# Mixing by half tiles into two PSUM banks, choosing the candidates ahead of the permutation, and a new order of calls

## The chip, the cores and the metric

The kernel runs on 1 core of one Trainium2 chip. The metric is the device time of one execution in microseconds (us). Times of instructions come from one profiled execution of the same program. The engines are called TensorE (PE in the rows; PEld is its weight load), VectorE (DVE), ScalarE (ACT), GpSimd (POOL) and SyncE (SP). Everything is in f32.

## What is computed

A batch of 512 samples, each with 256 dense features and 26 categorical ids. Cut to what matters:

```
e   = [tbl_f[ids[:, f]] for f in 26 tables]           # 512 x 26 x 64, gathered rows
x   = layer_norm(dense @ Wd.T)                        # 512 x 128
y   = layer_norm(e @ Ws.T)                            # 512 x 26 x 128
y   = layer_norm(einsum('bne,pn->bep', y, Wsi))       # 26 -> 32, mixes the tables
T   = concat(x, y.swapaxes(1, 2))                     # 512 x 33 x 128
Z   = T @ T.T per sample, lower triangle              # 512 x 528
z   = (layer_norm(Z @ Wl.T) * mask)[:, :384]          # the "link"
h   = relu([z, dense] @ W_top1 + b_top1)              # 512 wide
h   = relu(h @ W_top2 + b_top2)                       # 256 wide
out = h @ W_top3
```

## The kernel before

The batch is cut in four quarters of 128 samples, and each quarter in units of 16 pairs of samples (two halves of 64 samples run side by side); the last quarter ends with two units of 8. That makes 17 units, n = 0 to 16. The gathered rows of a unit stand in 3 or 4 "pairs" of tiles of 128 rows, and pairs are worked off in 32 strips of one or two, r = 0 to 31.

GpSimd does nothing but the 104 gathers (L374), two for a pair, one after the other, and waits for nobody after the start. For a strip, TensorE transposes the rows (`stage_t`, L490) and multiplies them by the Gram matrix of `Ws` (`stage_u`, L499), VectorE sums the squares, ScalarE takes the root and scales the rows (`scale1`, L974).

For a unit, in a chain from engine to engine:

- `stage_m` (L511) mixes the 26 tables of each sample into 32: one matmul for each tile of 128 rows, into one bank `pM`. Since 26 does not divide 128, a tile touches 5 or 6 samples, and its matmul has 32 columns for each.
- `copy_m` (ScalarE), then `stage_p` (L523): two matmuls of 64 rows, one for each half, into the two banks `pA`, then the layer norm (`affine2`, `square2`, `sum2`, `root2`, `invert2`, `norm2`).
- `stage_z` (L538): the products of each sample's 32 vectors, 128 x 34 each, in column groups of 32, into `pZ`.
- `copy_cross` (ScalarE, L1002) copies all 34 rows of the products to `crossed`.

Then, for a part of 32 samples (four to a quarter, 16 in all), `permute` (L551, 16 matmuls with slices of the unit matrix) turns the products so that pairs lie on partitions, into bank `pX`. `copy_lower` (ScalarE, L1009 to L1012) writes the lower half of each pair of candidates to `pairsT`, and `copy_upper` (VectorE, L1503) overwrites the chosen places with the upper half. For the first three quarters `link` (L566, L568), `transpose_z`, `top1` (L657) and `top2` (L665) follow for a whole quarter. The last quarter is done part by part: `link_part` (L609), `turn_u`, `sum_u`, `top1_part` (L628), `turn_h1`, `top2_part` (L641). `dense_parts` (L597) computes the dense share of the last quarter's first layer, once for each of the four parts. `idle_products` (L437) are products of zeros.

The order of the calls on each engine is written out by hand, strip by strip, and every engine works its list off in order; semaphores say what each call waits for. Of the 8 banks of PSUM, one each is `pT`, `pM`, `pZ`, `pX`, `pL`, `pW`, and two are `pA`.

## Time and profile before

| | |
|---|---|
| median of 3 runs | 182.36 us (182.29 to 182.61) |
| the profiled execution | 182.07 us, its span 180.3 us |
| TensorE busy | 167.0 us (93%) |
| VectorE, ScalarE, GpSimd busy | 120.2, 110.6, 103.0 us |
| mean granted TensorE clock | 0.991 of full |
| data moved | 8.75 MB, mostly in the first 50 us |

The span runs from the first to the last instruction; 1.8 us of the profiled execution's time lie around it. Rows below are of that execution. A matmul in f32 is issued as two matmul instructions, a transpose as one. The length of a TensorE row is that of overlapping instructions; what a call costs the engine is better read from its start and the next call's start, here called its pitch.

### The profile page before, as it was taken

Reading aid. Unit: us, or ns where it says so; the run is one execution under the profiler, and the core shown is the slowest. Engines: PE = TensorE matmul, PEld = TensorE weight load, DVE = VectorE, ACT = ScalarE, POOL = GpSimd, SP = SyncE. Lnnn points to the kernel's source line nnn. Section 1 sums busy time; section 2 is a strip of 40 time slices with the busy share of each in tenths; the row PEclk is TensorE's granted clock in tenths of the full one; section 3 lists DMA queues with packets and bytes.
Section 4 is the critical chain, followed back from the end, with each engine's and each line's share of the span. In section 5 each row is a group of like instructions: output and inputs, shape, how many; then the busy total and the mean of one; then the engine's idle time right before and its main releaser. Section 6 shows DMA issues by size and latency. Waiting matters only on the chain.

```text
span 180.3 us, 6629 instructions
## 1 busy us (share of the span) xinstructions
PE 167.0 (93%) x2678; PEld 119.6 (66%) x2678; DVE 120.2 (67%) x302; ACT 110.6 (61%) x355; POOL 103.0 (57%) x108
## 2 busy tenths in 40 slices
PE   6999899979999989999999999998999999999773
PEld 3484554649896966456967565696765787887552
DVE  3869767821965736587988767959847568777321
ACT  3112535794742368579868577984855885967430
POOL 2777777777777777777777777777774000000000
PEclk9999999999999999999999999999999999999996
DMA  4665535531111011111111111111111000000000
GB/s 109 176 185 153 159 76 177 153 105 33 30 26 32 22 25 33 29 24 29 28 32 26 32 23 33 22 31 27 25 33 22 4 0 4 4 5 4 5 4 1
DMA packets 8821, 8.75 MB, mean 49 GB/s; under 512 B 4477, under 2 KB 5559, under 8 KB 8791
## 3 DMA queue, kind: packets, MB, share of 16 engines
q1 hardware_dynamic: 5319, 4.86, 9.3%
q0 software_dynamic: 3328, 3.41, 9.1%
q8 instruction: 21, 0.34, 0.8%
q14 instruction: 9, 0.07, 0.1%
q10 hardware_dynamic: 144, 0.05, 0.1%
HBM read 8.32 MB, written 0.00 MB: 46 GB/s over the span
## 4 chain that ended last, share of the span: by engine, by line
PE 62%; ACT 19%; DVE 10%; issue 7%; ACTq 0%; DVEq 0%
PE pM L511 9%; PE pA L523 7%; PE pW L597 7%; ACT embs L974 7%; PE pZ L538 5%; PE pW L657 5%; PE pT L499 4%; PE pX L551 4%; PE pX L431 3%; PE pL L585 3%; ACT sq L988 3%; PE pT L490 3%; ACT crossed L1002 2%; DVE ss L1477 2%; PE pL L609 2%
## 5 line engine op out<-in xcount | busy, mean ns | idle before, releaser
L374 POOL DMA_INDIRECT emb<-in_tables,rows_sb x104 | 102.8, 989 | 34.4 <-issue 31.4
L974 ACT ACTIVATE embs<-emb,rstd 128x64 f32<-128x64 f32 x104 | 27.5, 336 | 3.1 <-DVE rstd L1457 2.7
L1467 DVE SCALAR_TENSOR_TENSOR y<-pA,gs_sb,shift 128x1024 f32<-128x1024 f32 (+1 forms) x17 | 20.6, 1214 | 8.2 <-PE pA L523 8.1
L1477 DVE TENSOR_REDUCE ss<-sq 128x32 f32<-128x1024 f32 (+1 forms) x17 | 19.6, 1151 | 6.5 <-ACT sq L988 6.4
L511 PE MATMUL pM<-mix_sb,embs 128*128 128x192 f32 (+4 forms) x130 | 21.4, 307 | 1.4 <-ACT embs L974 1.1
L1441 DVE TENSOR_TENSOR prod<-pT,emb 128x256 f32<-128x256 f32 (+1 forms) x32 | 11.8, 370 | 15.8 <-PE pT L499 15.6
L511 PEld LDWEIGHTS pM<-mix_sb,embs 128*128 128x128 f32 x130 | 19.2, 191 | 3.4 <-ACT embs L974 3.1
L1493 DVE TENSOR_TENSOR tx<-y,rstd 128x512 f32<-128x512 f32 (+1 forms) x34 | 20.8, 654 | 0.3
L499 PEld LDWEIGHTS pT<-gram,embT 128*128 128x128 f32 x104 | 14.6, 190 | 9.4 <-ACT embT L955 7.3
L499 PE MATMUL pT<-gram,embT 128*128 128x128 f32 x104 | 18.6, 292 | 1.0 <-ACT embT L955 0.7
L523 PE MATMUL pA<-m_sb,ws_sb 64*128 64x512 f32 (+1 forms) x68 | 18.3, 616 | 0.1
L988 ACT ACTIVATE sq<-y 128x1024 f32<-128x1024 f32 (+1 forms) x17 | 17.0, 1000 | 2.4 <-DVE y L1467 2.3
L955 ACT ACTIVATE embT<-pT 128x256 f32<-128x256 f32 (+1 forms) x32 | 10.8, 338 | 12.1 <-PE pT L490 12.0
L538 PE MATMUL pZ<-tx 128*32 128x34 f32 x1024 | 14.3, 199 | 0.6 <-issue 0.5
L538 PEld LDWEIGHTS pZ<-tx 128*32 128x32 f32 x1024 | 12.1, 109 | 3.9 <-issue 1.7
L1002 ACT ACTIVATE crossed<-pZ 128x272 f32<-128x272 f32 (+1 forms) x17 | 10.4, 610 | 6.7 <-PE pZ L538 6.5
L961 ACT ACTIVATE std<-ss,eps 128x4 f32<-128x4 f32 (+1 forms) x32 | 8.8, 288 | 7.7 <-DVE ss L1449 7.7
L982 ACT ACTIVATE m_sb<-pM 128x512 f32<-128x512 f32 (+1 forms) x17 | 9.7, 571 | 5.3 <-PE pM L511 5.1
L490 PE MATMUL pT<-eye_sb,emb 128*128 128x128 f32 x52 | 11.6, 285 | 0.9 <-DMA emb<-in_tables,rows_sb 0.8
L551 PE MATMUL pX<-crossed,eye_sb 128*32 128x64 f32 (+1 forms) x512 | 11.3, 225 | 0.9 <-ACT crossed L1002 0.8
L1449 DVE TENSOR_REDUCE ss<-prod 128x4 f32<-128x256 f32 (+1 forms) x32 | 11.6, 365 | 0.8
L490 PEld LDWEIGHTS pT<-eye_sb,emb 128*128 128x128 f32 x52 | 6.7, 144 | 8.1 <-issue 5.8
(126 smaller groups left out, 263.0 us busy)
## 6 DMA issues: line engine op xcount, KB each, us to landing
emb<-in_tables,rows_sb POOLq DMA_INDIRECT x104, 2.4
w_sb<-in_w SPq DMA_DIRECT2D x5, 256.0 KB, 3.1
wl_sb<-in_wl SPq DMA_DIRECT2D x4, 256.0 KB, 3.6
dense_sb<-in_dense SPq DMA_DIRECT2D x1, 512.0 KB
w_sb<-in_w SPq DMA_DIRECT2D x1, 512.0 KB
fold_sb<-in_fold SPq DMA_DIRECT2D x1, 256.0 KB
wsi_sb<-in_wsi SPq DMA_DIRECT2D x1, 208.0 KB, 2.4
wd_sb<-in_wd SPq DMA_DIRECT2D x1, 128.0 KB
```

Of the source, the lines that this page charges most:

```text
L374: pool.indirect_dma_start(emb[:, q, pair, D_SPARSE * half:D_SPARSE * (half + 1)], None, tables[:, :], bass.IndirectOffsetOnAxis(rows_sb[:, ...
L490: mm = pe.transpose(pT[:, P * (k - lo):P * (k - lo + 1)], emb[:, UNITS[n].q, k, :], eye_sb[:, :])
L499: mm = pe.matmul(pT[:, 2 * P + P * k:2 * P + P * (k + 1)], embT[:, r % 2, P * k:P * (k + 1)], gram[:, :], start=True, stop=True)
L511: mm = pe.matmul(pM[:, PROJ * first:PROJ * (first + count)], embs[:, u.q % 2, t, :], mix_sb[:, col:col + count, :].rearrange("p b c -> p ( ...
L523: mm = pe.matmul(pA[:, 512 * half:512 * half + w], ws_sb[rows, :], m_sb[rows, n % 2, 0:w], start=True, stop=True)
L538: mm = pe.matmul(pZ[rows, at:at + CROSS], tx[:, first + i, 1:1 + PROJ], tx[:, first + i, :], start=True, stop=True)
L551: mm = pe.matmul(pX[PROJ * j:PROJ * (j + 1), PG * (PERM * b4 + lo):PG * (PERM * b4 + hi)], eye_sb[:, PROJ * b4:PROJ * (b4 + 1)], crossed[: ...
L974: a = act.activation(embs[:, q % 2, k, cols], emb[:, q, k, cols], ACT.Copy, scale=rstd1[:, r % 2, at:at + 1])
L988: act.activation(sq2[:, n % 2, 0:w], y2[:, n % 2, 0:w], ACT.Square).then_inc(squared2, 1)
L1467: dve.scalar_tensor_tensor(y2[:, n % 2, 0:2 * u.size].rearrange("e (h b) c -> e h (b c)", h=2), pA[:, :].rearrange("e (h w) -> e h w", h=2 ...
L1477: dve.tensor_reduce(ss2[:, n % 2, 0:w], sq2[:, n % 2, 0:w], AX.X, ALU.add).then_inc(summed2, 1)
L1493: v = dve.tensor_tensor(tx[:, first + lo:first + hi, 1:1 + PROJ], y2[:, n % 2, lo:hi], rstd2[:, n % 2, lo:hi, None].broadcast_to([E, hi - ...
```

## The change

- **Mix by half tiles.** Each tile of 128 rows is now two tiers of 64 rows, each with other samples (`TIERS`, `TP`). `stage_m` issues a matmul of 64 rows for each tier, into a bank of its own. A half tile touches 2 to 4 samples of a tier, so a full unit has 352 columns per tier, where it had 608 columns of 128 rows; the number of matmuls doubles from 65 to 130 over the kernel. The host lays out rows, samples and `owner` to match.
- **Choose ahead of the permutation.** `copy_cross` copies 5 of 8 candidates for each of four lanes (20 values of 34 for each product), `choose` (VectorE, new, once per unit) overwrites the chosen places of `crossed` from `pZ`, and `permute` moves 32 or 40 columns a matmul instead of 64 or 72. `copy_pairs` (ScalarE) then does what `copy_lower` did; `copy_upper` is gone.
- **Banks.** The second bank of `pM` is taken from `pX`. `permute` writes into `pZ`, behind the products; so `stage_z` now waits for the unit before to be chosen and for every earlier part to be copied out.
- **`dense_parts`** loops over k outside and over the four column groups inside; before it was the other way round. The 20 matmuls of 128 columns are the same.
- **Order.** The lists of calls of TensorE, ScalarE and VectorE are rewritten. `idle_products` go from 15 to 21.

```diff
             def stage_m(n):
...
                 for t, first, count, col in segments:
-                    mm = pe.matmul(
-                        pM[:, PROJ * first:PROJ * (first + count)], embs[:, u.q % 2, t, :],
-                        mix_sb[:, col:col + count, :].rearrange("p b c -> p (b c)"),
-                        start=t == segments[0][0], stop=t == segments[-1][0], skip_group_check=True)
+                    for tier in range(TIERS):
+                        rows = slice(TP * tier, TP * (tier + 1))
+                        at = 512 * tier + PROJ * first
+                        mm = pe.matmul(
+                            pM[:, at:at + PROJ * count], embs[rows, u.q % 2, t, :],
+                            mix_sb[rows, col:col + count, :].rearrange("p b c -> p (b c)"),
+                            start=t == segments[0][0], stop=t == segments[-1][0], skip_group_check=True)
...
             def stage_z(n):
...
-                after(pe, cross_copied, n)
+                after(pe, cross_chosen, n)
+                after(pe, pairs_ready, parts_before(n))
...
             def dense_parts(r):
...
-                for c in range(K1):
-                    cols = slice(P * c, P * (c + 1))
-                    for k in range(KTOP):
-                        lhsT = bl_rep[:, k, :] if k < KZ else dense_sb[:, k - KZ, LAST * QB + PB * r:LAST * QB + PB * (r + 1)]
-                        mm = pe.matmul(pW[PB * c:PB * (c + 1), P * r:P * (r + 1)], lhsT, w1_sb[:, k, cols],
+                for k in range(KTOP):
+                    lhsT = bl_rep[:, k, :] if k < KZ else dense_sb[:, k - KZ, LAST * QB + PB * r:LAST * QB + PB * (r + 1)]
+                    for c in range(K1):
+                        mm = pe.matmul(pW[PB * c:PB * (c + 1), P * r:P * (r + 1)], lhsT, w1_sb[:, k, P * c:P * (c + 1)],
                                        start=k == 0, stop=k == KTOP - 1, skip_group_check=True)
...
             def copy_cross(n):
...
-                act.activation(crossed[:, u.q % 2, :, u.groups].rearrange("p c g -> p g c"),
-                               pZ[:, 0:CROSS * u.size // 2].rearrange("p (g c) -> p g c", c=CROSS),
-                               ACT.Copy).then_inc(cross_copied, 1)
+                act.activation(*candidates(n, 0, 0), ACT.Copy).then_inc(cross_copied, 1)
...
-            def copy_upper(part):
-                q, r = divmod(part, PARTS)
-                if part == 0:
+            def choose(n):
+
+                if n == 0:
                     dve.wait_ge(upper_in, 16)
-                dve.wait_ge(lower_ready, part + 1)
-                dve.copy_predicated(
-                    part_columns(q, r, 0, PAIR_TILES),
-                    upper_sb[:, None, :, None].broadcast_to([P, BLOCK, PAIR_TILES, PG]),
-                    permuted_slots(1 + PAIR_TILES, 1 + LANE_Q)).then_inc(upper_ready, 1)
+                dve.wait_ge(cross_copied, n + 1)
+                kept, crosses = candidates(n, 1 + PAIR_TILES, 1)
+                dve.copy_predicated(kept, upper_sb[:, None, :, :].broadcast_to([P, *kept.shape[1:]]),
+                                    crosses).then_inc(cross_chosen, 1)
```

The first place where the order matters is TensorE's list from strip 30 to strip 31, the last two. Before, in these rows, L490 and L499 are `stage_t` and `stage_u`, L511 `stage_m(14)`, L657 the last quarter of `top1(2)`, L523 `stage_p(14)`.

```order
L490 MATMUL pT<-eye_sb,emb 128x128 x2
L511 MATMUL pM<-mix_sb,embs 128x96
L511 MATMUL pM<-mix_sb,embs 128x192 x2
L511 MATMUL pM<-mix_sb,embs 128x128
L657 MATMUL pW<-hz,w_sb 128x128 x3
L499 MATMUL pT<-gram,embT 128x128 x2
L523 MATMUL pA<-m_sb,ws_sb 128x512 x2
L490 MATMUL pT<-eye_sb,emb 128x128
```

What followed strip 31 before, behind `permute(12)`: L499 `stage_u(31)`, L665 `top2(2)`, L609 `link_part(0)`, L538 `stage_z(13)`, L622 `turn_u(0)`, L511 the first matmul of `stage_m(15)`.

```order
L499 MATMUL pT<-gram,embT 128x128
L665 MATMUL pW<-w_sb,h 128x256 x4
L609 MATMUL pL<-wx,pairsT 32x128 x4
L609 MATMUL pL<-wl_sb,pairsT 32x128 x16
L538 MATMUL pZ<-tx 32x34 x32
L622 MATMUL pW<-eye_sb,u_sb 128x128
L511 MATMUL pM<-mix_sb,embs 128x64
```

After, from strip 30: L509 is `stage_t`, L630 `link_part(0)`, L518 `stage_u`, L533 `stage_m(14)`, L686 `top2(2)`, L545 `stage_p(14)`, L643 `turn_u(0)`.

```order
L509 MATMUL pT<-eye_sb,emb 128x128 x2
L630 MATMUL pL<-wx,pairsT 32x128 x4
L630 MATMUL pL<-wl_sb,pairsT 32x128 x16
L518 MATMUL pT<-gram,embT 128x128 x2
L533 MATMUL pM<-mix_sb,embs 128x64 x2
L533 MATMUL pM<-mix_sb,embs 128x96 x2
L533 MATMUL pM<-mix_sb,embs 128x128 x2
L533 MATMUL pM<-mix_sb,embs 128x64 x2
L686 MATMUL pW<-w_sb,h 128x256 x4
L545 MATMUL pA<-m_sb,ws_sb 128x512 x2
L509 MATMUL pT<-eye_sb,emb 128x128
L643 MATMUL pW<-eye_sb,u_sb 128x128
```

`link_part(0)` and `top2(2)` have moved from behind strip 31 to between strips 30 and 31, and the last piece of `top1` and `permute(12)` stand ahead of strip 30 now.

The second place is TensorE's list around the last two units, with the semaphores that each call waits for. Before: L628 is `top1_part(1)`, L538 `stage_z(15)` and then `stage_z(16)`, L634 `turn_h1(1)`, L609 `link_part(2)`, L641 `top2_part(1)`.

```order
L538 MATMUL pZ<-tx 32x34 [waits cross_copied,x_placed,t_ready]
L538 MATMUL pZ<-tx 32x34 x15
L634 MATMUL pW<-eye_sb,h_part 128x128 [waits h1_added]
L609 MATMUL pL<-wx,pairsT 32x128 [waits upper_ready,u_rooted,hz_ready]
L609 MATMUL pL<-wx,pairsT 32x128 x3
L609 MATMUL pL<-wl_sb,pairsT 32x128 x16
L641 MATMUL pW<-w_sb,h1T 32x64 [waits h1T_ready]
L641 MATMUL pW<-w_sb,h1T 32x64 x15
L538 MATMUL pZ<-tx 32x34 [waits cross_copied,x_placed,t_ready]
L538 MATMUL pZ<-tx 32x34 x15
L622 MATMUL pW<-eye_sb,u_sb 128x128 [waits pW_free,u_copied]
L617 MATMUL pL<-uss,same_sb 128x1 [waits u_squared,u_copied]
```

After: L662 is `top2_part(1)`, L561 `stage_z(15)` and `stage_z(16)`, L638 `sum_u(2)`, L643 `turn_u(2)`, L649 `top1_part(2)`, L574 the start of `permute(15)`.

```order
L662 MATMUL pW<-w_sb,h1T 32x64 [waits h1T_ready]
L662 MATMUL pW<-w_sb,h1T 32x64 x15
L561 MATMUL pZ<-tx 32x34 [waits cross_chosen,pairs_ready,x_placed,t_ready]
L561 MATMUL pZ<-tx 32x34 x15
L638 MATMUL pL<-uss,same_sb 128x1 [waits u_squared,u_copied]
L643 MATMUL pW<-eye_sb,u_sb 128x128 [waits pW_free,u_copied]
L561 MATMUL pZ<-tx 32x34 [waits cross_chosen,pairs_ready,x_placed,t_ready]
L561 MATMUL pZ<-tx 32x34 x15
L649 MATMUL pW<-w_sb,uT 32x128 [waits uT_ready]
L649 MATMUL pW<-w_sb,uT 32x128 x11
L574 MATMUL pZ<-crossed,eye_sb 32x40 [waits cross_chosen]
L574 MATMUL pZ<-crossed,eye_sb 32x32 x2
```

`stage_z(15)` has moved behind `link_part(2)` and `top2_part(1)`. It waits for `pairs_ready`, which ScalarE raises at the end of `copy_pairs(14)`, and `stage_z(16)` waits for `cross_chosen`, which VectorE raises with `choose(15)`.

## Rows read from the trace of the kernel before

**Rows 1.** Page of the profile: busy times and the 40 slices of the span.

```profile
PE 167.0 (93%) x2678; PEld 119.6 (66%) x2678; DVE 120.2 (67%) x302; ACT 110.6 (61%) x355; POOL 103.0 (57%) x108
POOL 2777777777777777777777777777774000000000
PEclk9999999999999999999999999999999999999996
```

**Rows 2.** The gathers' line: nanoseconds of one, us from issue to landing.

```profile
L374 POOL DMA_INDIRECT emb<-in_tables,rows_sb x104: 940/944/1707, 3.5 to 136.7; - x104
...
DMA to landing us min/median/max: 2.3/2.4/4.1
```

**Rows 3.** Timeline rows of GpSimd and TensorE: start, length, idle before.

```profile
33.69 1.19 POOL L374 DMA_INDIRECT emb<-in_tables,rows_sb  x1 [0.30 <-issue]
...
37.72 0.44 PE L490 MATMUL pT<-eye_sb,emb 128*128 128x128 f32 x2 [0.76 <-DMA emb<-in_tables,rows_sb]
...
134.23 0.94 POOL L374 DMA_INDIRECT emb<-in_tables,rows_sb  x1 [0.30 <-issue]
```

**Rows 4.** Chain that ended last: start, length, matmul instructions of one call.

```profile
40.18 3.26 PE pW L597 x40
...
171.16 1.23 PE pL L609 x40
```

**Rows 5.** TensorE timeline after 138 us; next start minus start is the pitch.

```profile
138.35 1.88 PE L568 MATMUL pL<-wl_sb,pairsT 128*128 128x512 f32 x4
140.07 0.61 PE L499 MATMUL pT<-gram,embT 128*128 128x128 f32 x4
...
142.19 0.77 PE L538 MATMUL pZ<-tx 128*32 128x34 f32 x64
142.89 0.55 PE L576 MATMUL pL<-eye_sb,zn 128*128 128x128 f32 x3
...
143.59 1.13 PE L523 MATMUL pA<-m_sb,ws_sb 64*128 64x512 f32 x4
144.68 2.27 PE L657 MATMUL pW<-hz,w_sb 128*128 128x128 f32 x18
...
146.79 0.38 PE L490 MATMUL pT<-eye_sb,emb 128*128 128x128 f32 x2
147.01 1.26 PE L511 MATMUL pM<-mix_sb,embs 128*128 128x96 f32 x8
148.11 0.83 PE L657 MATMUL pW<-hz,w_sb 128*128 128x128 f32 x6
...
150.38 0.33 PE L490 MATMUL pT<-eye_sb,emb 128*128 128x128 f32 x1
150.63 0.71 PE L551 MATMUL pX<-crossed,eye_sb 128*32 128x72 f32 x32
151.27 0.49 PE L499 MATMUL pT<-gram,embT 128*128 128x128 f32 x2
```

**Rows 6.** Three stretches: busy us (instructions), granted clock, DMA share.

```profile
137.40:146.80 9.40, 9.26 (x114) 6.49 (x113) 5.95 (x14) 8.20 (x29) 0.26 (x1) 1.00 0.02 5
146.80:171.10 24.30, 22.59 (x644) 18.37 (x642) 17.13 (x45) 16.62 (x62) 0.00 (x0) 1.00 0.02 4
171.10:180.30 9.20, 4.80 (x135) 3.74 (x134) 1.59 (x9) 1.88 (x9) 0.00 (x0) 0.82 0.02 2
```

**Rows 7.** Groups by line and form: busy us, mean ns, idle before.

```profile
L1002 ACT ACTIVATE crossed<-pZ 128x272 f32<-128x272 f32 x15 | 9.6, 637 | 5.5 <-PE pZ L538 5.3
...
L1503 DVE COPY_PREDICATED pairsT<-upper_sb,pX 128x128 f32<-128x128 int32 x16 | 4.7, 291 | 3.1 <-ACT pairsT L1012 2.8
L1009 ACT ACTIVATE pairsT<-pX 128x128 f32<-128x128 f32 x16 | 4.3, 270 | 2.2 <-PE pX L551 2.2
...
L1012 ACT ACTIVATE pairsT<-pX 32x32 f32<-32x32 f32 x16 | 3.0, 189 | 0.2
...
L1002 ACT ACTIVATE crossed<-pZ 128x136 f32<-128x136 f32 x2 | 0.8, 405 | 1.1 <-PE pZ L538 1.1
```

More of the change, by code:

```diff
@@ L47, in mix_blocks @@
     for t in range(HALF_TILES):
-        first, last = t * P // N_SPARSE, (t * P + P - 1) // N_SPARSE
+        first, last = t * TP // N_SPARSE, (t * TP + TP - 1) // N_SPARSE
         out.append((first, last + 1, col))
@@ L77, in segments @@
         for t, (first, end, col) in enumerate(MIX):
[L78 removed]
+            at, to = self.at // TIERS, (self.at + self.size) // TIERS
+            lo, hi = max(first, at), min(end, to)
             if lo < hi:
[L80 removed]
+                out.append((t, lo - at, hi - lo, col + lo - first))
         return out
@@ L711, in _ @@
-            stage_m(1)
+            idle_products(2, 1)
+            stage_p(1)
+            stage_t(6)
+            idle_products(2, 1)
+            stage_u(6)
             stage_z(0)
-            stage_t(6)
-            stage_p(1)
-            stage_u(6)
+            stage_m(2)
+            stage_t(7)
+            stage_u(7)
+            stage_p(2)
             dense_parts(0)
-            stage_t(7)
-            stage_m(2)
-            stage_u(7)
             permute(0)
-            stage_p(2)
@@ L724, in _ @@
             dense_parts(1)
             stage_t(8)
+            stage_z(1)
+            stage_u(8)
             stage_m(3)
-            stage_u(8)
+            idle_products(4, 1)
+            stage_p(3)
+            permute(1)
+            stage_t(9)
             dense_parts(2)
-            stage_p(3)
-            stage_z(1)
-            stage_t(9)
             idle_products(4, 1)
-            permute(1)
+            stage_z(2)
             stage_u(9)
             dense_parts(3)
-            stage_z(2)
@@ L759, in _ @@
+            link(0, 1, 2)
+            stage_u(12)
+            link(0, 2, 3)
+            link(0, 3, 4)
             stage_t(13)
+            stage_m(5)
+            stage_u(13)
+            stage_z(4)
             stage_p(5)
-            stage_u(13)
-            link(0, 1, 2)
-            link(0, 2, 3)
+            idle_products(6, 1)
             stage_t(14)
-            link(0, 3, 4)
+            idle_products(6, 1)
             stage_u(14)
             stage_m(6)
+            transpose_z(0)
@@ L782, in _ @@
             stage_m(7)
+            stage_t(16)
+            stage_z(5)
             stage_u(16)
-            stage_z(5)
             stage_p(7)
+            idle_products(8, 1)
+            permute(5)
+            idle_products(8, 1)
             stage_t(17)
-            permute(5)
+            idle_products(8, 1)
             stage_u(17)
@@ L791, in _ @@
             top2(0)
+            permute(6)
             stage_t(18)
-            permute(6)
+            stage_m(8)
             stage_u(18)
-            stage_m(8)
             stage_z(7)
+            stage_p(8)
             stage_t(19)
-            stage_p(8)
             permute(7)
             stage_u(19)
-            idle_products(9, 1)
             link(1, -1, 0)
+            link(1, 0, 1)
+            link(1, 1, 2)
             stage_t(20)
-            link(1, 0, 1)
+            link(1, 2, 3)
             stage_u(20)
@@ L905, in _ @@
             top2_part(1)
+            stage_z(15)
+            sum_u(2)
+            turn_u(2)
             stage_z(16)
-            turn_u(2)
-            sum_u(2)
+            top1_part(2)
             permute(15)
-            top1_part(2)
             turn_h1(2)
```

561 lines of the change are left out of this document (284 added, 277 removed).

## The prediction

> **What bounds the kernel now.** I read the page first: TensorE is busy 167.0 of 180.3 us, and its clock stands at full speed in every slice but the last [rows 1]. GpSimd's line shows something else: it works at the same pace until three quarters of the span and then stops. Its own line says why [rows 2]: 104 gathers, each 944 ns at the median, the first at 3.5 us and the last at 136.7 us, so one every (136.7 - 3.5) / 103 = 1.29 us, landed 2.4 us after issue at the median. It waits for nobody, so no order of TensorE's calls brings the last rows earlier than about 139 us.
>
> So there are two clocks: the gathers' and TensorE's. In the timeline, at strip 6, TensorE still waits for rows: the gather was issued at 33.69, and the transposes start at 37.72 after 0.76 us of idle, 1.6 us behind a median landing at 36.1 [rows 3]. At strip 30 the last gather is issued at 134.23 [rows 3], lands at 136.6, and the transposes start at 146.79 [rows 5]: TensorE is 10.2 us behind. In between lie the four `dense_parts`, 3.26 us each in the chain [rows 4]. From strip 30 on TensorE has 22.59 us of work in 24.30 us up to `link_part(3)` at about 171.1, and then 9.2 us of a chain of small steps, 4.80 us of it TensorE's [rows 6].
>
> A gain therefore has two places: the 10.2 us of lag, of which no more can be had than there is, and the work behind strip 30.
>
> **What the change costs and saves on TensorE.**
>
> *Dense parts.* `dense_parts` and `link_part` both issue 20 matmuls of 128 columns in column groups of 32, 40 instructions. With the group in the outer loop the call takes 3.26 us, with the group in the inner loop 1.23 us [rows 4]. The new loop has the second form: 4 x 2.03 = 8.1 us saved, all ahead of 62 us.
>
> *Mix.* `stage_m` now costs 1.10 us (147.01 to 148.11) for 608 columns. Matmuls of 64 rows in two banks are in the trace already: `stage_p`, two of 512 columns, has a pitch of 1.09 us, where two of 512 columns with 128 rows have 1.72 [rows 5]. Halved, 1.72 is 0.86; so the two run side by side, with 0.2 us for entry and exit. By these rows the new mix is 352 columns x 1.68 ns + 0.2 = 0.79 us, say 0.84 with short matmuls that do not hide their weights: 0.26 us less. Fifteen full units give 3.9 us, the two half ones (192 and 160 columns for 320 and 288) perhaps 0.1 us each: 4.1 us. The bounds: no side-by-side run at all gives 704 columns x 1.68 + 0.2 = 1.38 us, 0.28 us more than now per unit; no cost of entry gives 0.5 us less.
>
> The 0.2 us is a place where a rule speaks against the change. The Trainium skill, "TensorEngine Tiling (Array Packing)", section Key Properties, says that a change of tiling mode drains the engine, while tiles of one mode work independently. The trace agrees with both halves, by the pitch of 1.09 us. By the rule's drain alone, taken as twice 0.2 us around each mix, the saving would shrink to 0.1 us a unit; by its independence alone it would be 0.5.
>
> *Permute.* 16 matmuls of 64 or 72 columns have a pitch of 0.64 us (150.63 to 151.27); `stage_z`, 32 matmuls of 34 columns in the same form, has 0.70 us [rows 5]. Sixteen of 32 or 40 should take half of that and a little: 0.45 us. 16 x 0.19 = 3.0 us saved.
>
> *Idle products.* Six more of 256 columns at 0.43 us (half of 0.86) are 2.6 us, placed where strips are waited for.
>
> Together TensorE's work falls by 8.1 + 4.1 + 3.0 - 2.6 = 12.6 us, to some 154 us.
>
> **What it moves to the other engines.** `copy_cross` copies 160 values where it copied 272; between the rows for 136 (405 ns) and 272 (637 ns) [rows 7] that is 0.45 us, so ScalarE gains 0.19 us per unit. `choose` on 160 values is near the 291 ns of 128 values [rows 7], 0.35 us, 17 times for 16. Both are small. What matters is the place: `pZ` was free once `copy_cross` was done, and is now held until `choose`, and for the next part until `copy_pairs`. The bare loop is `stage_z` 0.70, copy 0.45, choose 0.35, permute 0.45, and `copy_pairs` 0.27 + 0.19 and a smaller one, 0.63 in all [rows 5, 7]: 2.6 us, some 4 with handovers. A unit's rows take 26 x 1.29 x 4 / 16 = 8.4 us to gather on the mean, so this hides in the first 130 us except where four units are worked off in a row.
>
> **The sum.** Savings ahead of strip 30 are 8.1 us and about 14 mixes and 12 permutations, 3.6 + 2.3 us: 14.0 us against a lag of 10.2. So TensorE meets the gathers well before strip 30, the extra idle products change nothing, and the gather's landing decides. I take strip 30 at 136.6 + 0.8 = 137.4 us, the 0.8 for the work of strip 29 queued ahead of it (`top1(2)` and `stage_p(13)` nearly fill the 5 us between the two). That is 9.4 us earlier than 146.8.
>
> From strip 30 to `link_part(3)` it was 24.3 us [rows 6]. Out of this go `permute(12)` 0.64 and the last piece of `top1` 0.7, which now stand ahead of strip 30; half of a us on three mixes (0.26, 0.1, 0.1); and 0.6 on three permutations, 1.9 us together. The rest of the list is the same work in another order. In come the two small `stage_z` of the end: from `stage_z(15)` to `link_part(3)` the new loop runs z 0.4, copy 0.4, choose 0.2, z 0.4, copy 0.4, choose 0.2, permute 0.45, `copy_pairs` 0.63, that is 3.1 us and seven handovers, 3.6; TensorE's own work there is 2.8 us. That adds 0.8. The old idle of 1.7 us stays as it is. So 24.3 - 1.9 + 0.8 = 23.2 us, and `link_part(3)` starts at 137.4 + 23.2 = 160.6. The last 9.2 us are unchanged: a span of 169.8, 10.5 us less. The profiled execution had 182.07 for a span of 180.3, 1.8 more, and lies 0.3 under the median of 182.36. **Forecast: 171.6 us**, 5.9% less.
>
> **The rivals.**
>
> *A: the lag is not all taken back, or the tail fills with waits.* ScalarE is busy 8.20 of 9.40 and 16.62 of 24.30 us in the stretches before and after strip 30 [rows 6]; with TensorE's queue shorter, its lists become the limit: each of the four parts needs copies for `turn_u`, `copy_pairs`, and the norms of three units. If the last stretch takes its old 24.3 us plus 2 us of waits, and strip 30 comes 2 us later, the time is 171.6 + 3.1 + 2 = 176.7. For it: the loop on `pZ`. Against: ScalarE's sum still leaves a third of the tail. Chance 0.24 for 174 to 181.
>
> *B: the tail shrinks more.* If side-by-side units and parts overlap as the work allows, TensorE's idle of 1.7 us in it goes too and the 0.8 for the loop does not come: 171.6 - 2.5 = 169.1. Chance 0.10 for under 169.5.
>
> *C: slower, by the clock.* Only the last stretch, where TensorE works 4.80 of 9.20 us, has a lower granted clock, 0.82; all else is 1.00 [rows 1, 6]. With 14 us less work ahead of strip 30 TensorE idles more. If the clock fell to its lower level, 1.2 of 2.4 GHz, in the gathered part, 10 us of gathers would hold some 8.5 us of work that takes 17: 7 us of lag for each 10 us. To be slower than before, 11 us must be lost: the lower level would have to hold for about 16 us. Against: the stretch from 0 to 40 us has idle too, and the clock holds. The Trainium skill, "TensorE: Matmul & The Clock Gate", section HAM oscillation, tells of gaps in TensorE's work that bring the lower level again and again; no row of before shows it ahead of 171 us. Chance 0.06.
>
> *D: no change.* The gathers do not bound, or the savings are eaten one for one: 0.02.
>
> **How the numbers follow.** The likeliest case, 169.5 to 174 us, has 0.58. The range takes in most of B and of A, the mix at its worse bound in the tail (some 1 us), and leaves out C and A's far end: 168.8 to 176.8 us. Two executions of this kernel differ by about 0.2%, so that is the bound for "same". Faster holds all of the main case, A and B: 0.92; same 0.02; slower 0.06.
>
> **What would show it.** In the profile after: `dense_parts` at about 1.2 us a call; `stage_m` at a pitch of 0.8 to 0.9; `permute` at 0.45; TensorE busy near 154 us; the gathers' line unchanged, ending at 137 to 138; strip 30's transposes at 137 to 138, with a wait for the gather at some strips after 60 us; `link_part(3)` near 161; a clock of 1.00 up to there. Wrong would be: strip 30 later than 140, waits of `stage_z` for `choose` or `copy_pairs` of over 1 us, a stretch with a lower clock, or `stage_m` at 1.3 us.

## The result and the profile after

The changed kernel took 181.16 us at the median of 20 runs (180.00 to 183.36), the kernel before 182.20 us (181.09 to 182.84) beside it: ratio 0.9953, 95% interval 0.9931 to 0.9976. That is 1.0 us less, half a per cent, where 10.8 us less were forecast, and outside the range. The profiled execution took 183.36 us, the longest of the 20, with a mean granted clock of 0.960 where the other 19 had 0.967 to 0.985, so it spent more time at the lower level than a typical run.

The page of the changed kernel, where [rows 1] gave that of before:

```profile
PE 163.7 (90%) x2820; PEld 111.2 (61%) x2820; DVE 124.3 (68%) x303; ACT 109.8 (60%) x355; POOL 102.1 (56%) x108
...
POOL 2777777777777777777777777777771000000000
PEclk9999999999999999999999999998559999999995
```

There is a hole in the clock near 126 to 136 us. TensorE's busy time fell by 3.3 us only, but 9.5 us of it lie in that hole, at half speed. Counted at full speed they are 4.7, so the work itself fell by some 8.0 us, still not by 12.6. The gathers ran as they did in [rows 2]:

```profile
L392 POOL DMA_INDIRECT emb<-in_tables,rows_sb x104: 940/944/1445, 3.5 to 135.9; - x104
```

Six stretches of the changed kernel (length, busy us and instructions of PE, PEld, DVE, ACT, POOL, then granted clock, DMA share, GB/s), the last two to be held against the last two of [rows 6]:

```profile
80.00:120.00 40.00, 37.77 (x694) 26.51 (x693) 32.44 (x69) 28.94 (x93) 30.83 (x31) 1.00 0.16 28
120.00:130.00 10.00, 7.40 (x192) 5.92 (x191) 7.01 (x14) 5.65 (x19) 7.56 (x9) 0.80 0.16 28
130.00:140.00 10.00, 10.00 (x61) 5.03 (x57) 4.78 (x10) 4.70 (x15) 5.31 (x6) 0.69 0.13 23
140.00:147.70 7.70, 7.70 (x152) 6.30 (x151) 4.80 (x11) 6.44 (x23) 0.00 (x0) 1.00 0.01 2
147.70:171.70 24.00, 21.19 (x624) 16.31 (x622) 18.16 (x45) 15.62 (x59) 0.00 (x0) 1.00 0.02 4
171.70:181.60 9.90, 5.36 (x134) 4.20 (x134) 1.59 (x9) 1.77 (x9) 0.00 (x0) 0.77 0.01 2
```

A granted clock of 0.80 over one 10 us and 0.69 over the next is 4.0 and 6.2 us at the lower of the two levels (1.2 of 2.4 GHz): 10.2 us in all. In the second stretch TensorE is busy for all 10.00 us and issues 61 matmul instructions; the first, a quarter idle, held 192 (other calls, so the two numbers are no exact measure of the speed).

TensorE's timeline of the changed kernel just ahead of that (start, length, idle before):

```profile
122.44 0.44 PE L509 MATMUL pT<-eye_sb,emb 128*128 128x128 f32 x2
123.56 0.71 PE L518 MATMUL pT<-gram,embT 128*128 128x128 f32 x4 [0.68 <-ACT embT L981]
124.70 0.49 PE L574 MATMUL pZ<-crossed,eye_sb 128*32 128x40 f32 x32 [0.44 <-DVE crossed L1530]
126.68 1.13 PE L561 MATMUL pZ<-tx 128*32 128x34 f32 x64 [1.48 <-DVE tx L1519]
127.75 0.69 PE L509 MATMUL pT<-eye_sb,emb 128*128 128x128 f32 x2
```

Three waits, 2.6 us of idle in the 4.2 us from strip 25 to `stage_z(11)`, the longest for `norm2(11)`; the lower level begins within the last of them, at 125.9 us. The Trainium skill, "TensorE: Matmul & The Clock Gate", section HAM oscillation, tells of single waits for data, longer than any of these, that bring the lower level again and again. The trace agrees in kind, with the two stretches at 0.80 and 0.69, but here the longest wait was 1.48 us.

VectorE in the same place, between strip 25 and `norm2(11)`:

```profile
121.84 0.42 DVE L1546 TENSOR_TENSOR h_sum<-pW,b_rep 128x256 f32<-128x256 f32 x1 [0.54 <-PE pW L686]
...
122.65 1.22 DVE L1503 TENSOR_REDUCE ss<-sq 128x32 f32<-128x1024 f32 x1
123.79 0.86 DVE L1530 COPY_PREDICATED crossed<-upper_sb,pZ 128x160 f32<-128x160 int32 x1
...
125.35 1.28 DVE L1519 TENSOR_TENSOR tx<-y,rstd 128x512 f32<-128x512 f32 x2
```

`choose` takes 0.86 us in this queue, ahead of the `norm2` that TensorE waits for. It is the same in the groups by form, here with `copy_cross`, which answers to [rows 7] (busy us, mean ns, idle before):

```profile
L1530 DVE COPY_PREDICATED crossed<-upper_sb,pZ 128x160 f32<-128x160 int32 x15 | 13.0, 864 | 7.5 <-ACT crossed L1030 7.5
L1030 ACT ACTIVATE crossed<-pZ 128x160 f32<-128x160 f32 x15 | 6.6, 442 | 2.9 <-PE pZ L561 2.9
L1530 DVE COPY_PREDICATED crossed<-upper_sb,pZ 128x80 f32<-128x80 int32 x2 | 1.0, 510 | 0.7 <-ACT crossed L1030 0.7
```

The waits of the changed kernel around the new chain (us in total, times, longest):

```profile
DVE crossed L1530 <- ACT crossed L1030: 8.2, 9, 2.1
PEld pZ L574 <- DVE crossed L1530: 6.6, 11, 1.2
PE pZ L574 <- DVE crossed L1530: 2.5, 5, 1.0
PEld pZ L561 <- DVE tx L1519: 2.4, 3, 1.6
PE pZ L561 <- DVE tx L1519: 1.8, 2, 1.5
```

Then the timeline of TensorE where [rows 5] was read, at the full clock, with the weight loads of the mix:

```profile
140.07 1.11 PE L533 MATMUL pM<-mix_sb,embs 64*128 64x64 f32 x16
141.11 0.71 PE L518 MATMUL pT<-gram,embT 128*128 128x128 f32 x4
...
144.52 0.50 PE L574 MATMUL pZ<-crossed,eye_sb 128*32 128x40 f32 x32
144.94 2.94 PE L678 MATMUL pW<-hz,w_sb 128*128 128x128 f32 x24
...
147.72 0.38 PE L509 MATMUL pT<-eye_sb,emb 128*128 128x128 f32 x2
```

```profile
140.07 0.97 PEld L533 LDWEIGHTS pM<-mix_sb,embs 64*128 64x128 f32 x16 [0.17 <-issue]
```

The pitch of this `stage_m` is 141.11 - 140.07 = 1.04 us. The call of unit 14 that [rows 5] show had 1.10, one of the shortest of before: over the full units the mean was 1.17 us (15 calls, 1.09 to 1.29), and it is 1.04 now (13 calls without a wait and at the full clock, 1.01 to 1.07). The pitch of `permute` is 0.42 where it was 0.64; and the dense parts in the chain take 1.23 and 1.14 us, where [rows 4] had 3.26:

```profile
44.27 1.23 PE pW L618 x40
...
45.81 1.14 PE pW L618 x40
```

How far TensorE is behind the gathers shows best as the time from the issue of a strip's last gather to the strip's transposes, both read from the timelines:

| | strip 8 | strip 16 | strip 26 | strip 30 | strips 8 to 26, us | gathers 8 to 26, us |
|---|---|---|---|---|---|---|
| before | 8.5 | 11.3 | 12.5 | 12.6 | 81.3 | 77.3 |
| after | 6.9 | 9.0 | 10.0 | 14.3 | 80.9 | 77.7 |
| e1_dense_only | 5.1 | 4.0 | 4.6 | 4.8 | 77.8 | 78.2 |
| e2_choose_inner | 6.6 | 8.6 | 8.0 | 12.2 | 78.9 | 77.6 |
| e4_dense_back | 10.6 | 16.9 | 17.9 | 21.9 | 84.3 | 77.0 |
| e6_fill | 6.0 | 8.5 | 7.2 | 9.0 | 78.9 | 77.6 |

From strip 8 to strip 26 the changed kernel took 80.9 us, 0.4 us less than before, although the mixes and permutations there were to save over 4 us. It went at the pace of its own lists and waits, not of the gathers. Held against e1, the changed kernel is 1.5 us later at strip 8 (46.88 for 45.35), 4.6 at strip 16 (82.82 for 78.18), still 4.6 at strip 26 (127.75 for 123.11), and 8.8 at strip 30. So the loss has two places: the strips up to 16, and the four strips from 26 to 30, where the clock is low.

### The profile page after: what moved, and what is told of

It is laid out like the page before. It is cut to its first block, busy times and chain, and to the rows that moved or that the text cites. A ratio compares the mean times of both kernels' runs of the same rounds, so it can differ in the third digit from the quotient of the medians.

```text
span 181.6 us, 6915 instructions
## 1 busy us (share of the span) xinstructions
PE 163.7 (90%) x2820; PEld 111.2 (61%) x2820; DVE 124.3 (68%) x303; ACT 109.8 (60%) x355; POOL 102.1 (56%) x108
## 4 chain that ended last, share of the span: by engine, by line
PE 58%; POOL 12%; DVE 9%; issue 8%; ACT 7%; DMA 4%; ACTq 0%; DVEq 0%
POOL emb L392 12%; PE pM L533 8%; PE pT L518 6%; PE pA L545 6%; PE pZ L561 6%; PE pL L590 5%; PE pW L678 5%; PE pZ L574 4%; PE pT L509 3%; DVE crossed L1530 3%; DMA emb<-in_tables,rows_sb 3%; PE pW L686 3%; PE pL L630 3%; PE pL L588 2%; ACT embs L1000 2%
## 5 line engine op out<-in xcount | busy, mean ns | idle before, releaser
L518 PE MATMUL pT<-gram,embT 128*128 128x128 f32 x104 | 20.0, 307 | 1.7 <-ACT embT L981 1.4
L518 PEld LDWEIGHTS pT<-gram,embT 128*128 128x128 f32 x104 | 15.1, 197 | 9.9 <-ACT embT L981 6.9
L533 PE MATMUL pM<-mix_sb,embs 64*128 64x96 f32 (+3 forms) x260 | 19.0, 287 | 0.7 <-ACT embs L1000 0.6
L1530 DVE COPY_PREDICATED crossed<-upper_sb,pZ 128x160 f32<-128x160 int32 (+1 forms) x17 | 14.0, 822 | 8.2 <-ACT crossed L1030 8.2
L545 PE MATMUL pA<-m_sb,ws_sb 64*128 64x512 f32 (+1 forms) x68 | 19.3, 645 | 0.2 <-ACT m_sb L1008 0.2
L533 PEld LDWEIGHTS pM<-mix_sb,embs 64*128 64x128 f32 x260 | 16.6, 196 | 3.8 <-ACT embs L1000 2.5
L561 PE MATMUL pZ<-tx 128*32 128x34 f32 x1024 | 13.8, 202 | 2.4 <-DVE tx L1519 1.8
L561 PEld LDWEIGHTS pZ<-tx 128*32 128x32 f32 x1024 | 11.7, 112 | 5.8 <-issue 2.5
L455 PE MATMUL pM<-zeros 128*128 128x256 f32 x42 | 12.4, 397 | 1.1 <-ACT m_sb L1008 1.1
L509 PE MATMUL pT<-eye_sb,emb 128*128 128x128 f32 x52 | 12.5, 304 | 0.1
L509 PEld LDWEIGHTS pT<-eye_sb,emb 128*128 128x128 f32 x52 | 6.4, 144 | 9.7 <-issue 7.5
```

The costliest lines, as they stand in the source:

```text
L509: mm = pe.transpose(pT[:, P * (k - lo):P * (k - lo + 1)], emb[:, UNITS[n].q, k, :], eye_sb[:, :])
L518: mm = pe.matmul(pT[:, 2 * P + P * k:2 * P + P * (k + 1)], embT[:, r % 2, P * k:P * (k + 1)], gram[:, :], start=True, stop=True)
L533: mm = pe.matmul(pM[:, at:at + PROJ * count], embs[rows, u.q % 2, t, :], mix_sb[rows, col:col + count, :].rearrange("p b c -> p (b c)"), s ...
L545: mm = pe.matmul(pA[:, 512 * half:512 * half + w], ws_sb[rows, :], m_sb[rows, n % 2, 0:w], start=True, stop=True)
L561: mm = pe.matmul(pZ[rows, at:at + CROSS], tx[:, first + i, 1:1 + PROJ], tx[:, first + i, :], start=True, stop=True)
L1530: dve.copy_predicated(kept, upper_sb[:, None, :, :].broadcast_to([P, *kept.shape[1:]]), crosses).then_inc(cross_chosen, 1)
```

## The experiments

All ratios are to the kernel before on the same chip, run beside it; its medians were 181.7 to 181.8 us. One hundredth of ratio is 1.8 us.

**e1_dense_only.** The kernel before with nothing of the change but the turned loops.

```diff
-                for c in range(K1):
-                    cols = slice(P * c, P * (c + 1))
-                    for k in range(KTOP):
+                for k in range(KTOP):
...
+                    for c in range(K1):
```

> The kernel before with the loops of dense_parts turned, nothing else. Theory 1 (the lag of TensorE behind the gathers can be taken back, and what took the gain in the whole change are its other parts): 8.1 us less work ahead of 62 us, strip 30 near 139 to 140 us instead of 146.8, the time 174 to 176 us, faster than the whole change. Theory 2 (work taken out early is given back as waits or as a lower clock ahead of strip 30): strip 30 at 144 or later, the time 179 to 182 us, and a stretch of lower clock or waits for gathers and handovers where the work was.

Measured: 174.64 us (173.93 to 175.61), ratio 0.9623 (0.9584 to 0.9662). This one edit of the five gives 6.9 us, nearly seven times what the whole change gives. Its timeline shows strip 30:

```profile
138.90 0.38 PE L490 MATMUL pT<-eye_sb,emb 128*128 128x128 f32 x2
```

Strip 30 stands at 138.90 us, 7.9 us earlier than before and 4.8 us behind the issue of its last gather, and the lag does not grow after strip 8. Work taken out ahead of 62 us arrives at strip 30 nearly whole: that part of the forecast was right. It is not shown that the gathers then decide. Among e1's waits between 50 and 140 us none is for a gather, and TensorE is busy:

```profile
70.00:100.00 30.00, 29.28 (x512) 21.10 (x511) 24.34 (x52) 23.88 (x75) 22.68 (x25) 1.00 0.15 28
```

TensorE's own list takes about as long there as the gathers do. In the kernel before it did so too, 11 to 13 us behind, from strip 10 on. So the rest of the change costs 3.3 hundredths, some 6 us, and the question is what does.

**e4_dense_back.** The changed kernel with the old dense loops, the diff of e1 the other way round.

> The changed kernel with the loops of dense_parts as before (3.26 us a call instead of 1.23). Theory 1 (TensorE's work ahead of strip 30 counts): strip 30 comes later and the time rises by 2 to 6 us, to 183 to 187. Theory 2 (the early work stands beside waits and is given back): the time rises by less than 1.5 us, and the clock between 120 and 137 us holds at full, because TensorE idles less.

Measured: 189.65 us (188.46 to 190.76), ratio 1.0418 (1.0368 to 1.0467), 8.4 us above the changed kernel by the ratios and more than either theory had. Four times 2.03 is 8.1: in the changed kernel each microsecond put on TensorE ahead of 62 us comes out whole at the end. A kernel that waited for its gathers would have hidden a part. Without the dense loops the change is 4% slower than before.

**e2_choose_inner.** The changed kernel with the axes of `choose` in another order: the same 160 values, but with the groups, which stand side by side in `crossed`, innermost.

```diff
-                dve.copy_predicated(kept, upper_sb[:, None, :, :].broadcast_to([P, *kept.shape[1:]]),
+                kept, crosses = (x.rearrange("p g j t -> p j t g") for x in (kept, crosses))
+                dve.copy_predicated(kept, upper_sb[:, :, :, None].broadcast_to([P, *kept.shape[1:]]),
```

> The changed kernel with the axes of choose in another order, the eight groups innermost, same elements. Theory 1 (the 866 ns of choose come from its stepped output, and stand in the chain from stage_z to permute and in VectorE's list): choose falls to 300 to 450 ns, 0.4 to 0.5 us less in each unit's chain, and the time falls by 1 to 3 us. Rival (choose costs what its PSUM source or its mask costs): choose stays over 700 ns and the time stays. A third outcome, choose shorter and the time the same, would say that VectorE has room and the handovers, not the length, hold the chain.

Its groups by form:

```profile
L1531 DVE COPY_PREDICATED crossed<-upper_sb,pZ 128x160 f32<-128x160 int32 x15 | 4.9, 325 | 8.0 <-ACT crossed L1030 8.0
L1531 DVE COPY_PREDICATED crossed<-upper_sb,pZ 128x80 f32<-128x80 int32 x2 | 0.5, 247 | 0.4 <-ACT crossed L1030 0.3
```

Measured: 178.80 us (177.97 to 179.62), ratio 0.9837 (0.9797 to 0.9878): 2.1 us less than the changed kernel. The strips from 8 to 26 take 78.9 us instead of 80.9, and TensorE's own wait for `choose` ahead of `permute` falls from 2.5 us in all to 0.5. So the length of `choose` was on the path, where the forecast had it hidden. The gap of strip 25 it does not explain. With `choose` at 325 ns the longest wait there is not shorter, and the lower level follows it, from 126.0 to 132.8 us:

```profile
124.61 0.97 PE L561 MATMUL pZ<-tx 128*32 128x34 f32 x64 [1.82 <-DVE tx L1519]
```

**e3_full_tiles.** The changed kernel with tiles of 128 rows (608 columns a unit), all else as changed, the second bank kept.

```diff
-TIERS = 2
+TIERS = 1
...
-        pM = bank("pM", TIERS)
+        pM = bank("pM", 2)
```

> The changed kernel with TIERS = 1: the mix by full tiles of 128 rows into one bank again, all else as changed. Theory 1 (the sixteen weight loads of a mix follow each other, so that the half tiles save only 0.06 us a unit): stage_m at 1.10 us, the time within 0.5% of the changed kernel. Rival (the half tiles do save what the halved columns promise, 0.26 us a unit, and it is spent elsewhere): 2 to 4 us slower than the changed kernel.

Measured: 182.23 us (180.03 to 186.02, 12 runs), ratio 0.9999 (0.9964 to 1.0034). Against 0.9953 the half tiles are worth 0.8 us, and the two intervals overlap. Its own timeline has the mix of unit 14, in whole tiles, at the pitch of before:

```profile
145.90 1.26 PE L533 MATMUL pM<-mix_sb,embs 128*128 128x96 f32 x8
147.00 1.89 PE L686 MATMUL pW<-w_sb,h 128*128 128x256 f32 x8
```

1.10 us with 8 instructions, where the changed kernel has 1.04 with 16 (over the full units, 1.17 and 1.04 on the mean). The columns fell from 608 to 352 a bank, by 42%, the time by 5 to 11%. The single records say why. These are the weight loads of the changed kernel's `stage_m` at 140.07, start in us:

```
140.073 140.080 | 140.181 140.188 | 140.291 140.297 | 140.402 140.409 | 140.514 140.521 | 140.626 140.632 | 140.737 140.744 | 140.849 140.856
```

The two tiles do load side by side, 7 ns apart; but each tile takes its next load only 111 ns after the last. From one matmul of a tile to the next it is 111 to 112 ns at the median over the whole kernel, with 32, 64 or 96 columns alike, and 138 with 128. In the kernel before, from one matmul instruction of the mix to the next it was 163 ns at the median with 192 columns, 136 with 160, 112 with 128, 85 with 96, so 0.85 to 0.89 ns a column. So a tile needs some 130 columns an instruction to be busy with columns and not with weights, and the half tiles have 88 on the mean. 8 loads x 0.111 is 0.89 us; the 0.15 that is left of the 1.04 is the last matmul and whatever the change of form costs, which these rows do not separate.

This run shows one thing more. Its profiled execution has the same gap at strip 25, waits of 0.47, 0.40 and 1.48 us, and there the clock stays up; the lower level comes later, for 3.4 us from 166.0, and at the end:

```profile
PEclk9999999999999999999999999999999999999696
```

So such a gap can pass without a fall of the clock.

**e5_old_order.** The mixes, the banks and the choice of the change with the short `choose` of e2, but the calls in the order of before, with `choose(n)` put in. One place of TensorE's list, against the changed kernel:

```diff
             stage_t(8)
-            stage_z(1)
+            stage_m(3)
             stage_u(8)
-            stage_m(3)
-            idle_products(4, 1)
+            dense_parts(2)
             stage_p(3)
-            permute(1)
+            stage_z(1)
```

> All of the change but the order of calls, with the short choose (groups innermost): half tiles, candidates chosen ahead, permutation into the bank of the products, turned dense loops, and the three lists of calls as before, choose(n) set in where its copy is done. Theory 1 (the new lists are what holds TensorE 4 to 6 us behind and opens the gap before the clock falls): 171 to 175 us, as the kernel with the dense loops alone or better, strip 26 within 2 us of its landing, full clock up to the end. Rival (the shared bank and the longer chain hold TensorE, whatever the order): 177 to 181 us, strip 26 over 4 us behind its landing.

Measured: 180.15 us (178.93 to 183.63, 8 runs), ratio 0.9890 (0.9852 to 0.9927), against 0.9837 for e2 with the new order. The old order is 1.0 us worse for this structure, by intervals that overlap a little, and in any case not better. So the new lists as a whole are not what holds TensorE; that theory fell.

**e6_fill.** e2 with four more idle products, in the gap ahead of `stage_z(11)`.

```diff
+            idle_products(12, 1)
             permute(10)
+            idle_products(12, 3)
             stage_z(11)
```

> The changed kernel with the short choose and four more idle products in the waits ahead of permute(10) and stage_z(11), where TensorE idles 2.5 us before the clock falls. Theory 1 (the idle there brings the lower clock): the clock stays full up to the last stretch, mean 0.985 or more, and the time falls by 1.5 to 3 us against 178.8. Rival (the clock falls for another reason, or would fall at the next gap): the mean stays below 0.98 and the time within 1 us of 178.8.

Measured: 176.35 us (175.61 to 176.80), ratio 0.9690 (0.9658 to 0.9722), 2.7 us less than e2, for 1.7 us of work more. The page's clock row and the stretch that was slow:

```profile
PEclk9999999999999999999999999999999999999998
...
120.00:130.00 10.00, 8.86 (x235) 6.47 (x235) 5.54 (x14) 6.11 (x23) 7.56 (x9) 1.00 0.12 28
130.00:140.00 10.00, 9.98 (x144) 6.03 (x143) 6.98 (x17) 7.71 (x24) 5.25 (x6) 1.00 0.11 24
```

No call came earlier for the products: strip 26 starts at 125.51 us in e6 and at 125.52 in e2. But from 130 to 140 us 144 matmul instructions are issued, where e2 issues 107, and strip 30 starts at 142.32 instead of 144.78. From there to the end both take 32.2 us, so all of the gain is clock. The other runs agree: the mean granted clock was 0.987 to 0.997 in the six runs of e6, 0.966 to 0.977 in those of e2.

**e7_dot_late.** e2 with `dot3(1)` behind `norm2(11)` in VectorE's list, so that the wait for `top2(1)` does not stand ahead of it.

```diff
-            dot3(1)
...
             norm2(11)
+            dot3(1)
```

> The changed kernel with the short choose and dot3(1) moved on VectorE from ahead of sum2(11) to behind norm2(11). dot3(1) waits for top2(1) and holds up sum2(11), choose(10) and norm2(11), for which TensorE waits. Theory 1 (this one place of the list opens the gap): stage_z(11) starts about 1.4 us earlier, the clock holds, the time falls by 2 to 4 us against 178.8. Rival (the gap only moves): less than 1 us.

Measured: 179.53 us (179.35 to 181.15), ratio 0.9898 (0.9861 to 0.9935): not better than e2. The gap ahead of `stage_z(11)` stayed (1.82 us in e2):

```profile
122.92 0.49 PE L574 MATMUL pZ<-crossed,eye_sb 128*32 128x40 f32 x32
125.24 1.13 PE L561 MATMUL pZ<-tx 128*32 128x34 f32 x64 [1.83 <-DVE tx L1519]
```

```profile
121.12 1.22 DVE L1503 TENSOR_REDUCE ss<-sq 128x32 f32<-128x1024 f32 x1 [1.04 <-ACT sq L1016]
```

VectorE now waits 1.04 us for ScalarE's `square2(11)`. Neither the shorter `choose` (e2) nor `dot3(1)` out of the way (here) closed the gap. It hangs on the chain from `stage_p(11)` to `norm2(11)`; which link of it would have to give was not tested.

**e8_old_order_full** and **e9_own_bank_old.** e8 is e5 with whole tiles; e9 is e8 with `permute` in a bank of its own, so that `stage_z` waits for `choose` alone.

```diff
-            return pZ[:, 512 - BLOCK * PERM * PG:512].rearrange("k (b t g) -> k b t g", t=PERM, g=PG)[:, :, lo:hi, :]
+            return pX[:, 0:BLOCK * PERM * PG].rearrange("k (b t g) -> k b t g", t=PERM, g=PG)[:, :, lo:hi, :]
...
-                after(pe, pairs_ready, parts_before(n))
```

> As the kernel with all of the change but the order, with the mix by full tiles again. Theory 1 (half tiles save some 0.06 us a unit, since the weight loads follow each other): the same time within 0.3% with and without half tiles. Rival (half tiles cost, by the two changes of tiling mode around each mix): faster by 0.5 us or more without them. Second rival (they pay): slower by 1 us or more without them.

> Calls in the order of before, full tiles, candidates chosen ahead with the short choose, but the permutation in a bank of its own: stage_z waits for choose of the unit before, no longer for copy_pairs. Beside the kernel with the shared bank in the same order (179.7 us). Theory 1 (the shared bank is what holds TensorE): 174 to 176 us, as the kernel with the dense loops alone. Theory 2 (the place of choose between copy_cross and permute is, in an order made for the shorter chain): 178 to 180 us, and permute still waits 4 us or more for choose.

Measured: e8 179.66 us (179.54 to 181.71), ratio 0.9898 (0.9855 to 0.9941), the same as e5: in the old order half tiles are worth nothing that can be measured. e9 176.56 us (175.76 to 178.13), ratio 0.9710 (0.9665 to 0.9754): the shared bank cost 3.4 us there. That lies between the two theories: the bank was the larger part, and a smaller one is left. In e8's waits stands the line that the new bank removes, and the two that it leaves:

```profile
PEld pZ L574 <- DVE crossed L1526: 8.1, 10, 1.7
PE pZ L574 <- DVE crossed L1526: 4.6, 6, 1.3
PE pZ L561 <- ACT pairsT L1033: 3.2, 3, 1.3
```

Apart from a sum of the start that went to another bank, e9 differs from e1 in the choice ahead of the permutation alone, and is 0.9 hundredths slower, with `permute` still waiting 4.3 us for `choose` where e1's waits 0.5 for `copy_cross`. Moved ahead, the choice costs more than the narrower permutation saves (about 0.2 us in each of 16 calls), and the waits are the likely reason.

**e10_own_bank_new** and **e11_no_idle.** e10 is e6 with whole tiles and the bank of its own; e11 is e10 less nine of the idle products between strips 5 and 17.

```diff
-            idle_products(2, 1)
-            idle_products(2, 1)
-            idle_products(4, 1)
...
-            idle_products(8, 1)
```

> The changed order with the short choose and the filled gap (176.35 us), full tiles instead of half tiles, and the permutation in a bank of its own. Theory 1 (the shared bank costs, also in the order that was made for it): 172 to 174.5 us. Theory 2 (the new order hides the waits on the bank): within 0.8 us of 176.35.

> As the one before (changed order, own bank, filled gap), with nine idle products between strips 5 and 17 taken out. Theory 1 (they are work in a list that TensorE is late with, nine times 0.43 us): strip 16 comes 2 to 4 us earlier and the time falls by 1 to 3 us. Theory 2 (they stand in waits and hold the clock): strip 16 no earlier, or a stretch of lower clock between 40 and 90 us and 1 to 4 us more.

Measured: e10 176.40 us (176.04 to 176.83), ratio 0.9703 (0.9661 to 0.9745), no different from e6: in the new order neither the shared bank nor the half tiles matter, unless one gains what the other loses. e11 175.41 us (174.87 to 176.12), ratio 0.9647 (0.9604 to 0.9691): without the nine products it is 1.0 us faster. In the profiled executions the way there is not the one of the first theory. Strip 16 starts at 80.67 us instead of 82.39, but strip 30 at the same time (142.81 and 142.80). The page of e11 says where the 1.7 us went:

```profile
PEclk9999999999999999999969999999999999999998
```

From 87.8 to 91.2 us the clock was at its lower level, which it was not in e10, and `top2(0)` took 3.52 us there, 1.99 in e10. Some of the nine products had stood just ahead of that place, so here they may have held the clock up, as the second theory had it. Of the 0.8 us by which e11's span is shorter, 0.6 lie in TensorE's last two pieces of work (0.70 and 0.40 us, where e10 has 1.12 and 0.60): the lower level of the end came at 173.1 us, in e10 at 170.6. The mean clock of the other runs is much the same in both (0.988 to 0.994, and 0.989 to 0.996), so what makes up the microsecond in them is not shown.

**e12_tail.** e1 with the changed kernel's lists from strip 29 on. One place of TensorE's list, against e1:

```diff
             stage_t(30)
-            stage_m(14)
-            top1(2, 3, 4)
+            link_part(0)
             stage_u(30)
+            stage_m(14)
+            top2(2)
             stage_p(14)
```

> The kernel before with the turned loops of the dense parts, in the order of before up to strip 28 and with the changed kernel's lists from strip 29 on (link_part(0) and top2(2) ahead of strip 31); mixes by whole tiles, choice behind the permutation. Theory 1, the new lists' tail is the part of the new order that is worth keeping: in the two kernels with the short choice and the new lists, the time from strip 30 on TensorE to the end of the span was 32.2 us, with the old lists and the turned loops alone 33.2 us; so about 1 us less than the 174.64 us of the turned loops alone, 173 to 174 us, ratio 0.952 to 0.958. Theory 2, the tail's 32.2 us belong to the chain they stood in (a choice ahead of the permutation, later gathers already in), not to the lists: then 174.3 to 176 us, ratio 0.959 to 0.969, the same as the turned loops alone or slower.

Measured: 176.20 us (175.63 to 177.61), ratio 0.9712 (0.9677 to 0.9747), slower than e1 by 0.9 hundredths. Strip 30 starts at 140.70 us instead of 138.90, since more work stands ahead of it, and the rest takes 33.5 us, not less than e1's 33.2. The shorter ends of e2 and e6 belonged to their chain, as the second theory had it; the time is even a little above its range. No other kernel of the study beats the turned loops alone.

**Where the gain went.** By the ratios, from the change (0.9953) to the turned loops alone (0.9623): short `choose` 1.16 hundredths (e2); the gap that brings the clock down 1.47 (e6); half tiles and bank -0.13 (e10); nine idle products 0.56 (e11); what is left to e1 0.24. In us: 2.1, 2.7, -0.2, 1.0 and 0.4, 6.0 in all. By the intervals each step is uncertain by some 0.9 to 1.1 us, so the first two stand and the two small ones do not. The 1.0 of the idle products stands only because e10 and e11 ran side by side (176.04 to 176.83 us, and 174.87 to 176.12). Of the 4.6 us that were lost to e1 by strip 16, the short `choose` gave back 1.0 (strip 16 at 81.78 in e2) and the nine products 1.7; the remaining 1.9 were not taken apart.

## Why the prediction was wrong

- **What bounds the kernel.** Right in that work taken out ahead of strip 30 is had back behind it: in e1 the 8.1 us brought strip 30 7.9 us forward, to 138.9 us. That the gathers decide once the lag is gone is shown by no run: between 50 and 140 us e1 has no wait for a gather, and e9 a single one of 1.1 us.
- **Dense parts, -8.1 us.** Right in size (1.23 and 1.14 us a call) and, by e4 (8.4 us), whole on the path.
- **Mix, -4.1 us.** Too large by half; measured 0.13 us a full unit on the mean (1.17 to 1.04), about 1.9 us over the kernel, and 0 to 0.8 us in the time (e3, e8). The working took the columns, 352 x 1.68 = 0.59 us and 0.2, from `stage_p`, whose instructions carry 512 columns each, and gave short matmuls 0.05 us for weights that they do not hide. That was the mis-sized term: the 8 weight loads of a tile need 0.89 us, 0.30 more than its columns. The tiles do run side by side, with loads 7 ns apart. The Trainium skill, "TensorEngine Tiling (Array Packing)", section Key Properties, says too that tiles load and multiply independently, and the trace agrees. Each tile is simply bound by its own loads. The Trainium skill, "TensorE: Matmul & The Clock Gate", section LDWEIGHTS, estimates a load by its columns over 1.2, 107 ns for 128, whatever the rows; the trace agrees with its 111 ns. Halving the rows of a tile halves the columns of `rhs` and leaves the load as long as it was.
- **Permute, -3.0 us.** Right in its own time (0.42 us), wrong in what it was worth: `permute` now waits for `choose`, 2.5 us on TensorE and 6.6 us at its weight loads in the changed kernel, and in e9 against e1 the choice with its narrower permutation came out slower.
- **`choose`, 0.35 us, hidden.** Wrong twice. It takes 0.86 us: the 291 ns of [rows 7] is for values that are written side by side, and the new call steps from one candidate to the next. And it is not hidden. The prediction put the loop on `pZ` at 2.6 us, against 8.4 us of gathers, and so looked at the mean over the span; strip by strip, TensorE waits for `choose` ahead of `permute` and `stage_z`, and shortening it gave 2.1 us (e2).
- **"TensorE meets the gathers well before strip 30".** This is the step that failed. Of the 14.0 us ahead of strip 30 the 8.1 are there by e4, of the mixes' 3.6 about half came, the permutations' 2.3 were spent on waits, and waits, idle products and the clock took back more than that. At strip 16, with all of the 8.1 behind it, the changed kernel was 3.2 us earlier than before (82.82 for 86.00) where e1 was 7.8. Strip 26 was 10.0 us behind the issue of its last gather, after 12.5 before; strip 30 14.3 after 12.6, with the slow clock in between. It started at 147.72 us, where 137.4 was forecast and 146.79 was the old value.
- **"The extra idle products change nothing".** Wrong since it hung on the step before: with TensorE behind, taking nine of them out brought strip 16 1.7 us forward and the time down by 1.0 us (e11). Four others, in the gap of strip 25, gave 2.7 us (e6).
- **The tail, 23.2 + 9.2 us.** Nearly right: 24.0 and 9.9 us. The half units' `choose` stands twice in its chain, 0.52 us each where 0.2 was put, which is most of the 0.8. The chain of the changed kernel:

```profile
167.90 0.32 ACT crossed L1030
168.24 0.52 DVE crossed L1530
...
169.53 0.33 ACT crossed L1030
169.88 0.52 DVE crossed L1530
...
171.70 1.43 PE pL L630 x38
```

- **The rivals.** A named the right family, a lag that is not taken back and waits on the loop of `pZ`, but not its size: it stopped at 181. C had the clock as mechanism, at 0.06, and looked for the gaps in the wrong state: it supposed a TensorE that idles because it is early. The gap came where it was late, waiting for VectorE. The lower level stood for 10.2 us in the profiled execution, 6.8 in that of e2, and taking it away was worth 2.7 us.
- **The bound for "same".** The 0.2% came from three runs; the twenty of the kernel before in the result spread over 1.0% (181.09 to 182.84 us).

What stays open: what makes up the 1.0 us of the nine idle products in the runs that were not profiled; why the gap of strip 25 brought the clock down in the changed kernel and in e2, but not in the profiled execution of e3; what link of the norm's chain opens that gap; and the split between the half tiles and the shared bank in the new order, which were undone in one kernel.

## What to carry to other kernels

Price a matmul stage by its weight loads as well as by its columns (here 111 ns a load against 0.84 ns a column), and take the larger. When an operation is moved onto a path with a handover on both sides, read its price from a row with the same innermost step, and look at who waits for it strip by strip, not at the mean over the span. Before calling idle products free or wasted, look at the clock as well as at the list: nine of them cost time here, and four in another place gave it. Test a bundle's parts alone: here one edit of a few lines gave 6.9 us, and the others together took six sevenths of it back.

## What the runs showed of the hardware

- `copy_predicated` of 128 x 160 values took 864 ns with a step between the innermost values of its destination and 325 ns with the groups innermost, side by side in the destination and stepped in the source; of 128 x 80, 510 and 247 ns. That is (864 - 510) / 80 = 4.4 ns a value against (325 - 247) / 80 = 1.0. The Trainium skill, "Vector Engine (DVE) Microarchitecture Reference", section 5.2, gives full rate only to adjacent pairs of values and up to 2.5 ns a column for steps; the direction agrees, the 4.4 ns measured here is more.
- Two tiles of 64 rows loaded weights 7 ns apart, so side by side, but each tile took a load of 64 x 128 only every 111 ns, and its matmuls of 32 to 96 columns followed at the same 111 to 112 ns (medians).
- 2.6 us of idle spread over 4.2 us of TensorE's list, none of it longer than 1.48 us at a time, ended in 10.2 us at 1.2 GHz, of which TensorE was busy for all but the first 0.75. The same place with 2.5 us of idle in e2 had 6.8 us at 1.2 GHz, and with 2.35 us in the profiled execution of e3 none. Four idle products of 256 columns in that place, in e6, kept the clock at its upper level until the last stretch.
